# Where the weights of a transformer's second half are loaded in a fused eight-core kernel

## The chip, the cores and the metric

The kernel runs on all 8 cores of one Trainium2 chip, one batch row per core, with no exchange between cores. The metric is the device time in microseconds of the slowest core. Times of other executions of the same program lie within about 0.15% of each other here.

## The reference

Four layers, each an attention and a feed-forward part, act on x: 8 rows of 512 tokens and 128 channels, float32. Each part is wrapped the same way, here for one part of layer l:

```
h = layernorm(x) * (1 + scale) + shift        # scale, shift, gate from silu(c) @ wmod
x = x + gate * part(h)
```

The parts, in order: layer 0, a linear attention and a feed-forward layer in which 64 small experts each pick one token of every 16 (`inner = relu(sel @ f1 + bias)`, `inter = inner @ f2`: the **routed experts**, whose second product is the **down product**); layer 1, a recurrent attention whose state decays token by token (the **decay attention**) and a top-2 layer of 8 experts; layer 2, a causal softmax attention with 16 heads and a top-2 layer of adapters over a shared feed-forward part; layer 3, a softmax attention with 8 heads whose values are summed over heads (so the kernel sums the columns of Wv once), and a block that works on the 63 highest-scored tokens of each row. "Second half" is layers 2 and 3.

## The kernel before

Everything stays in on-chip memory: X is held as 128 channels (partitions) by 512 tokens, and each engine has a program of its own that runs through all layers in a fixed order (`first_pe`, `second_pe` and so on for TensorE, likewise for ScalarE, VectorE and GpSimd). Engines are kept in step by counting semaphores: `at(name, n)` is the count at which the n-th event of that name has happened, and `loaded(engine, group)` makes an engine wait until all DMAs of a group have landed (16 per DMA). Where TensorE would be idle, short products of zeros are put in (`warm`, L391) to keep its clock up.

SyncE (SP) issues nearly all DMAs. Its program is written out by hand in `_(sync)`, from L2289 on. First it issues every group of the dictionary `loads` in order, 34 DMAs (L2293): x, the columns of small vectors, the modulation weights, the weights of layers 0 and 1, and then the groups a2_in, wide_in, f2_in_w, a3_in and f3_in for layers 2 and 3. Then it waits until the 128 down products of layer 0 are done (`f0_down`, TensorE L587), and loads choose_bits (1152 KB, into the memory of the routed experts' weights, L2296) and eight fills of an image in HBM (1024 KB, L2301 and L2303). Next come the copies with which the attention of layer 2 gathers its operands (`pairs_sync`), when its parts are made, then the mask, the copies for layer 3 and the output.

Who waits for the groups named in the change:

- wide_in holds Wv of layer 3 (128 x 1024, 4-byte elements, 512 KB), its bias (4 KB) and a table `earlier` (224 KB). VectorE waits for it in `row_sums_dve` (L2282), between the last update of X in layer 0 (`add_to_x`, L449) and the layernorm of the decay attention; it makes the row sums at L2283 and L2284. The layernorm's own work on VectorE begins at L438. VectorE waits for the group again at L1959, near the end.
- a2_in holds the weights of the attention of layer 2 (192 and 64 KB) and the constants from "causal" to "iota" (425 KB); a3_in holds 128 KB. GpSimd waits for both in `a1_pool` (L979, L980), ahead of 12 small products on these weights (L986 to L988), which TensorE uses in `qk_fold_pe` (L999, L1001) after the decay attention. Others wait for a2_in at the start of the attention of layer 2.
- f2_in_w (`turned`, 1728 KB) is waited for by TensorE at L1604, and f3_in (192, 64, 256 and 256 KB) at L1834.

The layer of routed experts on TensorE is `f0_pe`: logits, transposes and selection (L546 to L561), 64 up products (L568), 128 down products in four blocks of 32 (L587), each block behind a bias add on VectorE (L653) and a ReLU on ScalarE (L618), then turns (L595) and a product that puts the tokens back (L603). The decay attention ends with the update of X at L964, which brings `ln_x1` to 6.

Of the kernel before, what the change touches and what calls it, by code (L numbers as in the profile page):

```python
# [7 lines left out]
I32 = mybir.dt.int32  # L8
# [221 lines left out]
def build(nc, d, out):  # L230
    with ExitStack() as ctx:
        def sb(name, shape, dt=F32):
            return ctx.enter_context(nc.sbuf_tensor(name, shape, dt))
# [3 lines left out]
        def sem(name):  # L237
            name = PLACE.get(name, (name,))[0]
            if name not in sems:
                sems[name] = ctx.enter_context(nc.semaphore(name))  # L240
            return sems[name]
# [15 lines left out]
        earlier = sb("earlier", [128, 896], BF16)  # L257
# [83 lines left out]
        wv3_wide, bv3_row = spare[:, 6144:7168], spare2[0:1, 896:1920]  # L341
# [11 lines left out]
        def at(name, n=None):  # L353
            n = PER.get(name, 1) if n is None else n
            return (PLACE[name][1] if name in PLACE else 0) + n
# [5 lines left out]
        def half_of(v):  # L361
            return slice(v * (T // 2), v * (T // 2) + T // 2)
# [1810 lines left out]
        def const_part(first, last):  # L2173
            a, b = CONST_AT[first][0], sum(CONST_AT[last])
            return const[:, a:b], d["const"][:, a:b]

        maw2 = d["L1_attn_time_maa_w2"]
        loads = {
            "x_in": [(X[:], d["x"])],
            "columns_in": [(columns[:], d["columns"])],  # L2180
            "wmod0_in": [(wmod[:, 0], d["wmod"][:, 0])],
            "a0_in": [(wkv0[:], d["kv0"]), (wq0[:], d["L0_attn_Wq"]), const_part("same16", "group8")],
            "wmod_in": [(wmod[:, 1:4], d["wmod"][:, 1:4])],
            "f0_up_in": [(ctl[:], d["controller"]), (f1, d["L0_ffn_f1"].rearrange("d n s f -> d (n s) f"))],
            "f0_down_in": [(f2, d["f0_down"])],
            "a1_in": [(w1mix[:], d["L1_attn_time_maa_w1"]), (w2mix[:], maw2[0:4].rearrange("s d c -> (s d) c")), (w2mix4[:], maw2[4]),
                      (dw1[:], d["L1_attn_time_decay_w1"]), (dw2[:], d["decay_out"]), (w5[:], d["rkvgo"]), const_part("sum_in", "level")],
            "spreads_in": [(spreads[:].bitcast(I32), d["spread"])],
            "f1_in_w": [(gw1[:], d["L1_ffn_gate_w"]), (w1s[:], d["L1_ffn_w1"].rearrange("e d h -> d e h")),
                        (w3s[:], d["L1_ffn_w3"].rearrange("e d h -> d e h")), (w2s[:], d["f1_down"])],  # L2190
            "a2_in": [(wqkv2[:], d["L2_attn_w_qkv"]), (wout2[:], d["L2_attn_w_out"]), const_part("causal", "iota")],
            "wide_in": [(wv3_wide, d["L3_attn_Wv"]), (bv3_row, d["bv3_row"]), (earlier[:].bitcast(I32), d["earlier"])],
            "f2_in_w": [(turned[:], d["f2_turned"])],
            "a3_in": [(wqk3[:], d["qk3"])],
            "f3_in": [(wqkv4[:], d["qkv4"]), (wo4[:], d["L3_ffn_wo"]), (w14[:], d["L3_ffn_w1"]), (w24[:], d["L3_ffn_w2"].rearrange("(f p) d -> p f d", p=128))],
# [6 lines left out]
        }  # L2202

        def loaded(engine, group):
            engine.wait_ge(sem(group), 16 * len(loads.get(group, [None])))

        def prep():
            seen["prep"] += 1
# [80 lines left out]
        @block.sync  # L2289
        def _(sync):  # L2290
            for group, copies in loads.items():
                for dst, src in copies:
                    sync.dma_start(dst, src).then_inc(sem(group), 16)  # L2293

            sync.wait_ge(sem("f0_down"), at("f0_down"))
            sync.dma_start(choose_bits, d["stack_const"]).then_inc(sem("choose_in"), 16)  # L2296
            for which in range(2):
                for n, slot in enumerate((MAX_SLOT[8], 7)):
                    to = image[8][which].rearrange("(h s r) n -> s h r n", h=2, s=8)[slot]
                    rest = d["fill_rows"][0, which * (1 - n)].rearrange("(h r) n -> h r n", h=2)  # L2300
                    sync.dma_start(to, rest).then_inc(sem("image_rest"), 16)  # L2301
                for n, slot in enumerate((MAX_SLOT[16], 7)):
                    sync.dma_start(image[16][which][128 * slot:128 * slot + 128], d["fill_rows"][1, which * (1 - n)]).then_inc(sem("image_rest"), 16)  # L2303
            sync.wait_ge(sem("image_rest"), 128)
            pairs_sync(sync, 8, 0)
            sync.wait_ge(sem("ln_x2"), at("ln_x2", 2))
            sync.dma_start(msk, d["mask"].rearrange("(t p) c -> p t c", p=128)).then_inc(sem("mask_in"), 16)
            pairs_sync(sync, 16, 1)
            for v in range(2):
                sync.wait_ge(sem("x_done"), at("x_done", v + 1))  # L2310
                sync.dma_start(out[:, half_of(v)], X2[:, half_of(v)]).then_inc(sem("x_saved"), 16)
            sync.wait_ge(sem("x_saved"), 32)
# [106 lines left out]
```

## Time and profile before

| | |
|---|---|
| median of 3 runs | 348.88 us (348.53 to 349.05) |
| the profiled execution | 347.91 us, its slowest core's span 346.1 us (core 5) |
| spans of the cores | 339.1 to 346.1 us |
| TensorE busy (matmul) | 319.2 us, 92% of the span |
| VectorE, ScalarE, GpSimd busy | 199.7, 150.8 and 33.7 us |
| chain that ended last | TensorE 69%, VectorE 19%, ScalarE 7%, "issue" 4%, DMA 1% |
| transferred | 22.58 MB in 14367 packets |

The span runs from a core's first to its last instruction; the time around it (1.8 us here) is launch and end. A span is cut into 40 slices on the page, 8.65 us each. "Issue" is time in which an engine waited for nothing that the profile shows. PEclk is the clock granted to TensorE as a share of its full speed. Queue q1 carries the DMAs that SP issues; q8 and q14 are marked "instruction".

### The profile page before, as it was taken

Reading aid. Unit: us, or ns where it says so; the run is one execution under the profiler, and the core shown is the slowest. Engines: PE = TensorE matmul, PEld = TensorE weight load, DVE = VectorE, ACT = ScalarE, POOL = GpSimd, SP = SyncE. Lnnn points to the kernel's source line nnn. Section 1 sums busy time; section 2 is a strip of 40 time slices with the busy share of each in tenths; the row PEclk is TensorE's granted clock in tenths of the full one; section 3 lists DMA queues with packets and bytes.
Section 4 is the critical chain, followed back from the end, with each engine's and each line's share of the span. In section 5 each row is a group of like instructions: output and inputs, shape, how many; then the busy total and the mean of one; then the engine's idle time right before and its main releaser. Section 6 shows DMA issues by size and latency. Waiting matters only on the chain.

```text
span 346.1 us, 5966 instructions; the slowest of 8 cores (339.1 to 346.1 us)
## 1 busy us (share of the span) xinstructions
PE 319.2 (92%) x2381; PEld 184.7 (53%) x2381; DVE 199.7 (58%) x543; ACT 150.8 (44%) x259; POOL 33.7 (10%) x74
## 2 busy tenths in 40 slices
PE   6899979999898999798899999999998999998996
PEld 4677679548773465333234643446643222777773
DVE  2644624476665756868781367653559750357763
ACT  2323241437343463466786324222735677231131
POOL 5000004000000007113232000000030000000000
PEclk9899987899999899989999999999999999999999
DMA  7998946000000006600000300000342000000000
GB/s 165 313 319 243 292 163 222 39 2 2 6 0 1 0 2 182 183 2 1 2 1 2 121 0 1 2 0 0 86 137 83 0 2 1 2 1 0 2 0 32
DMA packets 14367, 22.58 MB, mean 65 GB/s; under 512 B 3799, under 2 KB 11961, under 8 KB 13626
## 3 DMA queue, kind: packets, MB, share of 16 engines
q1 hardware_dynamic: 14048, 22.04, 21.6%
q8 instruction: 19, 0.31, 0.4%
q10 hardware_dynamic: 290, 0.14, 0.2%
q14 instruction: 10, 0.08, 0.1%
HBM read 18.77 MB, written 4.46 MB: 67 GB/s over the span
## 4 chain that ended last, share of the span: by engine, by line
PE 69%; DVE 19%; ACT 7%; issue 4%; DMA 1%; DVEq 0%; ACTq 0%
PE banks L1395 9%; PE banks L391 7%; PE banks L1422 4%; PE banks L411 3%; DVE banks L1533 3%; PE banks L1377 3%; PE banks L415 3%; PE banks L1342 3%; PE banks L1617 2%; PE banks L1618 2%; DVE small L1536 2%; PE banks L587 2%; DMA const<-in_const 1%; ACT rstd L428 1%; PE banks L603 1%
## 5 line engine op out<-in xcount | busy, mean ns | idle before, releaser
L391 PE MATMUL banks<-zerosb_wide,zerosb 128*128 128x256 bf16 x502 | 67.8, 281 | 1.3 <-POOL zerosb_wide L2336 1.3
L391 PEld LDWEIGHTS banks<-zerosb_wide,zerosb 128*128 128x128 bf16 x502 | 49.3, 102 | 17.8 <-issue 7.0
L1466 ACT ACTIVATE wide<-banks 128x1024 f32<-128x1024 f32 (+3 forms) x48 | 38.5, 811 | 12.7 <-PE banks L1377 11.7
L1395 PE MATMUL banks<-wide 128*64 128x512 f32 (+3 forms) x192 | 41.3, 520 | 0.0
L1533 DVE CUSTOM_DVE_ANT_0 banks<-banks,const 128x128 f32<-128x128 f32 (+3 forms) x64 | 30.3, 516 | 10.0 <-PE banks L1422 9.8
L1422 PE MATMUL banks<-tiles 128*128 128x512 bf16 (+4 forms) x96 | 26.3, 334 | 5.5 <-DVE small L1533 3.5
L1536 DVE TENSOR_REDUCE small<-banks 128x1 f32<-128x512 f32 x32 | 20.4, 686 | 6.3 <-PE banks L1422 6.2
L1422 PEld LDWEIGHTS banks<-tiles 64*128 64x128 bf16 (+1 forms) x96 | 7.8, 94 | 29.0 <-DVE small L1533 13.5
L1377 PE MATMUL banks<-tiles 128*128 128x512 bf16 (+4 forms) x96 | 21.7, 329 | 0.8 <-ACT tiles L1477 0.7
L425 ACT ACTIVATE sq<-banks 128x256 f32<-128x256 f32 x18 | 6.9, 385 | 32.8 <-PE banks L411 32.5
L1395 PEld LDWEIGHTS banks<-wide 128*64 128x64 f32 x192 | 10.2, 138 | 15.1 <-issue 12.9
L1499 POOL TENSOR_SCALAR_AFFINE_SELECT wide<-wide 128x256 f32<-128x256 f32 x32 | 13.0, 407 | 35.9 <-ACT wide L1466 35.9
L438 DVE TENSOR_TENSOR sq<-banks,rstd 128x256 f32<-128x256 f32 x14 | 5.3, 420 | 14.9 <-ACT rstd L431 14.9
L1519 DVE COPY sq<-banks 32x512 f32<-32x512 f32 x4 | 2.8, 690 | 18.3 <-PE banks L1395 18.3
L1488 POOL TENSOR_TENSOR wide<-state,const 128x1024 f32<-128x1024 f32 x2 | 4.7, 2358 | 74.0 <-ACT state L1241 74.0
L415 PE MATMUL banks<-sq,const 128*128 128x256 f32 x36 | 11.7, 456 | 0.1
L1476 ACT ACTIVATE tiles<-banks 2x512 bf16<-2x512 f32 x12 | 7.1, 589 | 10.5 <-PE banks L1406 10.4
L411 PE MATMUL banks<-X,const 128*128 128x256 f32 x28 | 9.5, 471 | 1.6 <-DMA const<-in_const 1.4
L1377 PEld LDWEIGHTS banks<-tiles 64*128 64x128 bf16 (+1 forms) x96 | 5.9, 95 | 9.5 <-issue 3.2
L428 ACT ACTIVATE rstd<-banks,const 128x256 f32<-128x256 f32 x18 | 8.3, 476 | 4.2 <-PE banks L415 4.2
L1702 ACT ACTIVATE wide<-banks 128x512 f32<-128x512 f32 x8 | 4.8, 598 | 12.2 <-PE banks L1618 12.2
L1342 PE MATMUL banks<-tiles,f 128*128 128x512 bf16 x36 | 9.2, 381 | 0.2
(466 smaller groups left out, 552.6 us busy)
## 6 DMA issues: line engine op xcount, KB each, us to landing
tiles<-image SPq DMA_DIRECT2D x20, 128.0 KB, 2.9
f<-in_L_ffn_f SPq DMA_DIRECT2D x1, 2048.0 KB, 16.4
f<-in_f_down SPq DMA_DIRECT2D x1, 2048.0 KB, 21.6
turned<-in_f_turned SPq DMA_DIRECT2D x1, 1728.0 KB, 13.1
wide<-in_wmod SPq DMA_DIRECT2D x1, 1152.0 KB, 9.7
f<-in_stack_const SPq DMA_DIRECT2D x1, 1152.0 KB, 7.2
wide<-in_mask SPq DMA_DIRECT2D x1, 1024.0 KB, 5.0
image<-tiles SPq DMA_DIRECT2D x4, 192.0 KB, 3.1
```

The lines of the kernel that those rows point to most:

```text
L391: nc.tensor.matmul(ps[place["bank"]][:, 0:256], zerosb[:], zerosb_wide[:], start=True, stop=True)
L411: nc.tensor.matmul(b[v], k("center"), src[:, half_of(v)], start=True, stop=True).then_inc(sem(f"ln_mean{th}"), 1)
L415: nc.tensor.matmul(b[2 + v], mean_m, s[:, half_of(v)], start=True, stop=True).then_inc(sem(f"ln_var{th}"), 1)
L428: nc.scalar.activation(r[:, half_of(v)], b[2 + v], ACT.Ln, bias=k("eps")[:, 0:1]).then_inc(sem(f"ln_log{th}"), 1)
L1342: i = nc.tensor.matmul(ps[bank], choose[:, j, which, 2 * a + unit, :], parts[a][which][j], start=(j == 0), stop=(j == 2))
L1377: i = nc.tensor.matmul(banks[:, t_banks(t).start + half, o:T], k_stack[s][r, 128 * j:128 * j + 128], q_stack[s][r, o:T], start=True, stop= ...
L1395: i = nc.tensor.matmul(ps[PV_BANK][64 * half:64 * half + 64, o:T], values[:, c:c + 64], exps[:, ring(v).start + half, o:T], start=v % (ste ...
L1422: nc.tensor.matmul(ps[S_BANK[half]][:, 0:L], q_stack[s][r, 128 * i:128 * i + 128], k_stack[s][r, 0:L], start=True, stop=True, tile_positio ...
L1466: nc.scalar.activation(exps[:, ring(t), o:T], banks[:, t_banks(t), o:T], ACT.Exp).then_inc(sem("att_exp"), 1)
L1499: nc.gpsimd.affine_select(exps[:, ring(t), o:o + 128], exps[:, ring(t), o:o + 128], [[0, 2], [1, 128]], ALU.is_ge, 0.0, base=0, channel_mu ...
L1533: nc.vector.tensor_tensor_reduce(ps[S_BANK[half]][:, 0:L], ps[S_BANK[half]][:, 0:L], k("causal")[:, T - L:T], 1.0, -3.0e38, ALU.add, ALU.m ...
L1536: nc.vector.tensor_reduce(top, ps[S_BANK[half]], AX.X, ALU.max).then_inc(sem("att_max"), 1)
```

## The change

The five groups leave `loads` and become `loads_late`. SP issues wide_in, a2_in and a3_in (7 DMAs, 740 + 681 + 128 = 1549 KB) once the down products of the routed experts are done, ahead of choose_bits and the fills. It issues f2_in_w and f3_in (5 DMAs, 2496 KB) after the fills have landed and once `ln_x1` has come to 6. The waits of the other engines stay as they are, and so do all destinations in memory.

```diff
--- before.py
+++ after.py
@@ -2188,8 +2188,11 @@
             "spreads_in": [(spreads[:].bitcast(I32), d["spread"])],
             "f1_in_w": [(gw1[:], d["L1_ffn_gate_w"]), (w1s[:], d["L1_ffn_w1"].rearrange("e d h -> d e h")),
                         (w3s[:], d["L1_ffn_w3"].rearrange("e d h -> d e h")), (w2s[:], d["f1_down"])],
+        }
+
+        loads_late = {
+            "wide_in": [(wv3_wide, d["L3_attn_Wv"]), (bv3_row, d["bv3_row"]), (earlier[:].bitcast(I32), d["earlier"])],
             "a2_in": [(wqkv2[:], d["L2_attn_w_qkv"]), (wout2[:], d["L2_attn_w_out"]), const_part("causal", "iota")],
-            "wide_in": [(wv3_wide, d["L3_attn_Wv"]), (bv3_row, d["bv3_row"]), (earlier[:].bitcast(I32), d["earlier"])],
             "f2_in_w": [(turned[:], d["f2_turned"])],
             "a3_in": [(wqk3[:], d["qk3"])],
             "f3_in": [(wqkv4[:], d["qkv4"]), (wo4[:], d["L3_ffn_wo"]), (w14[:], d["L3_ffn_w1"]), (w24[:], d["L3_ffn_w2"].rearrange("(f p) d -> p f d", p=128))],
@@ -2202,7 +2205,7 @@
         }
 
         def loaded(engine, group):
-            engine.wait_ge(sem(group), 16 * len(loads.get(group, [None])))
+            engine.wait_ge(sem(group), 16 * len(loads.get(group, loads_late.get(group, [None]))))
 
         def prep():
             seen["prep"] += 1
@@ -2292,7 +2295,13 @@
                 for dst, src in copies:
                     sync.dma_start(dst, src).then_inc(sem(group), 16)
 
+            def load_late(groups):
+                for group in groups:
+                    for dst, src in loads_late[group]:
+                        sync.dma_start(dst, src).then_inc(sem(group), 16)
+
             sync.wait_ge(sem("f0_down"), at("f0_down"))
+            load_late(("wide_in", "a2_in", "a3_in"))
             sync.dma_start(choose_bits, d["stack_const"]).then_inc(sem("choose_in"), 16)
             for which in range(2):
                 for n, slot in enumerate((MAX_SLOT[8], 7)):
@@ -2302,6 +2311,8 @@
                 for n, slot in enumerate((MAX_SLOT[16], 7)):
                     sync.dma_start(image[16][which][128 * slot:128 * slot + 128], d["fill_rows"][1, which * (1 - n)]).then_inc(sem("image_rest"), 16)
             sync.wait_ge(sem("image_rest"), 128)
+            sync.wait_ge(sem("ln_x1"), at("ln_x1", 6))
+            load_late(("f2_in_w", "f3_in"))
             pairs_sync(sync, 8, 0)
             sync.wait_ge(sem("ln_x2"), at("ln_x2", 2))
             sync.dma_start(msk, d["mask"].rearrange("(t p) c -> p t c", p=128)).then_inc(sem("mask_in"), 16)
```

## Rows read from the trace of the kernel before

**Rows 1.** The page, 40 equal slices of core 5's span: GB/s of the transfers

```profile
GB/s 165 313 319 243 292 163 222 39 2 2 6 0 1 0 2 182 183 2 1 2 1 2 121 0 1 2 0 0 86 137 83 0 2 1 2 1 0 2 0 32
```

**Rows 2.** Table of cores: span and mean granted clock

```profile
core 2: 339.7 us, clock 1.000
...
core 4: 343.8 us, clock 0.973
core 5: 346.1 us, clock 0.970
core 6: 345.0 us, clock 0.975
```

**Rows 3.** Chain of waits, core 5: start us, us, what

```profile
43.81 1.17 PE banks L587 x33
44.98 1.50 issue
46.48 4.58 PE banks L587 x95
```

**Rows 4.** Timeline, L587 after the stop: cores 6, 4, 2 in this order

```profile
47.12 5.38 PE L587 MATMUL banks<-wide,f 128*64 128x64 f32 x95 [2.71 <-issue]
...
47.53 3.02 PE L587 MATMUL banks<-wide,f 128*64 128x64 f32 x95 [1.87 <-issue]
...
46.83 3.02 PE L587 MATMUL banks<-wide,f 128*64 128x64 f32 x95 [1.22 <-issue]
```

**Rows 5.** Core 5: instructions started (columns PE, PEld); queues in 40.2-44.1, 44.1-44.4, 76.8-77.0, 95.5-118 us

```profile
0.00:40.22 40.22, 35.10 (x208) 24.84 (x209) 20.72 (x62) 11.25 (x24) 6.19 (x17) 0.96 0.91 263
...
0.00:76.90 76.90, 69.11 (x589) 50.51 (x589) 37.51 (x89) 23.81 (x45) 9.84 (x31) 0.91 0.66 198
0.00:81.40 81.40, 73.61 (x713) 53.97 (x715) 40.77 (x98) 27.52 (x52) 9.84 (x31) 0.92 0.62 187
...
q1 hardware_dynamic: 113, 1.25, 102.5%
...
q8 instruction: 1, 0.02, 19.3%
...
q8 instruction: 1, 0.02, 34.1%
...
q14 instruction: 1, 0.01, 0.1%
```

**Rows 6.** Windows, core 5: stretch, us, busy (x) PE PEld DVE ACT POOL, PEclk, DMA, GB/s

```profile
44.00:47.00 3.00, 1.50 (x46) 1.42 (x45) 0.16 (x1) 2.29 (x3) 0.00 (x0) 0.94 0.88 292
47.00:51.10 4.10, 4.10 (x90) 4.02 (x87) 1.06 (x2) 1.04 (x1) 0.00 (x0) 0.62 0.22 71
...
58.30:63.00 4.70, 4.70 (x16) 3.41 (x15) 3.21 (x4) 1.25 (x3) 0.00 (x0) 0.50 0.21 70
```

**Rows 7.** Timeline of SP's queue, core 5: issues

```profile
28.33 3.02 SPq L2293 DMA_DIRECT2D w2s<-in_f_down  x1
...
34.56 0.43 SPq L2293 DMA_DIRECT2D turned<-in_f_turned  x1
```

**Rows 8.** DMA issues, core 5: KB, us from issue to landing

```profile
turned<-in_f_turned SPq DMA_DIRECT2D x1, 1728.0 KB, 13.1
...
f<-in_stack_const SPq DMA_DIRECT2D x1, 1152.0 KB, 7.2
...
w2s<-in_f_down SPq DMA_DIRECT2D x1, 256.0 KB, 5.9
```

**Rows 9.** Timeline: SP released and row sums on core 2; X update on core 5

```profile
49.87 0.33 SPq L2296 DMA_DIRECT2D f<-in_stack_const  x1
...
57.43 1.22 DVE L2283 TENSOR_REDUCE wv<-wide 128x128 f32<-128x1024 f32 x1
...
60.29 0.76 DVE L438 TENSOR_TENSOR sq<-banks,rstd 128x256 f32<-128x256 f32 x2 [0.52 <-ACT rstd L431]
...
98.01 0.92 DVE L964 SCALAR_TENSOR_TENSOR X<-banks,mods,X 128x256 f32<-128x256 f32 x2 [0.46 <-PE banks L815]
```

## Prediction

> **What bounds the kernel now.** I read the page first. TensorE is busy almost everywhere, so time can only come from places where it stands still or runs slow. The page's slices show the transfers: close to full bandwidth (up to 319 GB/s) from the start to about 48 us, and a second burst at 52 to 60 us [rows 1]. Next the table of cores: the slowest, core 5, takes 346.1 us, core 2 only 339.7 us, with the same work; the difference goes with the granted clock, 0.970 against 1.000 [rows 2]. What follows must explain both.
>
> Then the chain of waits of core 5. In the routed experts' down products (128 matmuls at L587) TensorE does 33, stops for 1.50 us with the label "issue" (nothing that the profile shows is being waited for), and does the other 95 [rows 3]. The timeline of other cores has the same stop, after the same 33rd matmul: 2.71 us on core 6, 1.87 on core 4, 1.22 on core 2 [rows 4]. A stop at the same instruction that differs in length is not a data dependence: the vectors it multiplies were made, since the chain names no other engine.
>
> The DMA view says what it is. Each core fetches TensorE's instructions in blocks of 16 KB on its own queue q8. By counts of TensorE instructions started (matmuls plus weight loads), a block is fetched on core 5 at 76.9 us (589 + 589 = 1178 started) and one at 81.4 us (713 + 715 = 1428), with the queues empty: one is asked for every 250 or so. Three blocks before 1178 is some 420, and that count (208 + 209 = 417) is reached at 40.2 us. But from 40.2 to 44.1 us the queues carry the bulk loads alone (113 packets at 102.5% of the 16 engines), and the block goes out only between 44.1 and 44.4 us [rows 5]. It is 4 us late; TensorE runs out of instructions at 44.98 us and goes on at 46.48 us. So the stop is an instruction block behind bulk loads, and those loads are of the second half, used after 100 us at the earliest.
>
> It costs twice. In the stretch 44 to 47 us TensorE is busy only 1.50 of 3.00 us, and the granted clock in the next stretch is 0.62, a mix of its levels 1.2 and 2.4 GHz [rows 6]; core 2, with the shortest stop, has 1.000 over its whole span [rows 2]. Hence the remaining 95 matmuls take 4.58 us on core 5 and 5.38 on core 6, against 3.02 on cores 2 and 4 [rows 3, 4].
>
> **The change, part by part.**
>
> *Removed from the first run: 12 DMAs, 4045 KB.* The last load that stays there, w2s, is issued at 28.33 for 3.02 us and lands 5.9 us later, at 37.3 us at the latest [rows 7, 8]. The block wanted at 40.2 us finds idle queues. After going out at 44.1 to 44.4 it let TensorE run on at 46.48, some 2.3 us later [rows 3, 5]; from 40.2 that is 42.5 us, ahead of the 44.98 at which it is missed. The stop goes whole, and TensorE keeps its activity, so I expect the clock at 1.00 there. Gain by core: core 5, 1.50 + (4.58 - 3.02) = 3.06 us; core 6, 2.71 + (5.38 - 3.02) = 5.07 us; core 4, 1.87 us; core 2, 1.22 us. What is late next: ScalarE's second ReLU, which on core 2 ends as the third block of matmuls would begin; a few tenths at most, and I count zero.
>
> *Moved batch 1: wide_in, a2_in, a3_in, 7 DMAs, 1549 KB, once the down products are done.* SP issues them in about 0.4 us each, 3 us in all [rows 7], ahead of choose_bits and the image fills (2176 KB), which are wanted by the attention after 128 us. Two engines wait for this batch. VectorE waits for wide_in ahead of its row sums (L2283): on core 2 SP is released at 49.87 and the row sums start at 57.43, 7.56 us later, and VectorE has 0.52 us of idle time behind them, so 8.1 us are to be had [rows 9]. wide_in is 740 KB and first in the queue. Nearest row: 1152 KB issued into an idle queue land in 7.2 us [rows 8]. With 0.8 us for the two issues ahead of its last DMA that gives at most 8.0 us for the larger transfer; 740 KB in proportion are 4.6 + 0.8 = 5.4. Cost zero, bounded above by 0.5 us. Queued behind that wait on VectorE are the row sums and the next layernorm's L438, which TensorE would wait for. GpSimd waits for a2_in and a3_in before its 12 small products; they end 3 us later, near 60 us, and TensorE wants them at 100 us. The next block but one (asked for one block before 1178, at some 925 started) meets the batch, as it meets the second burst today; it is not missed before the count is 1178, which is past 70 us [rows 5], when the queues are empty again. Cost zero; without that cover it would be a stop of 1.2 to 2.7 us as now [rows 4].
>
> *Moved batch 2: f2_in_w and f3_in, 5 DMAs, 2496 KB, once X of the decay attention is done (the update at 98.01 us [rows 9]).* SP's next work is the gathering of the attention's parts, after 128 us, and at 318 GB/s plus a landing time of 2 to 3 us the batch is in by 109 us; first use is the adapters' products after 198 us. The expert layer computes beside it from weights already there. No block of TensorE falls between 95.5 and 118 us; one of 8 KB for another engine does (q14) [rows 5], and can be late as that of TensorE was, but in the fast stretches those engines issue far fewer instructions per microsecond. Cost zero; if one ran dry, 1 to 3 us.
>
> *The sum.* If only this place changes, core 5 ends at 346.1 - 3.06 = 343.0, core 4 at 343.8 - 1.87 = 341.9, core 6 at 345.0 - 5.07 = 339.9 [rows 2 to 4]. Core 5 has another slow stretch of its own, 58.3 to 63 us at clock 0.50 [rows 6], up to 2.35 us of work; core 2, at clock 1.000, doesn't have it, so it hangs on how the times fall, and may go when they shift. So the slowest core gains 3.1 to 4.2 us, being then core 5 or core 4. The profiled execution (347.91 us around its 346.1 us span) is 0.97 us under the median of 348.88, so the median's slowest core has probably lost more at such places; I take 4.0 us, near the upper of the two. 348.88 - 4.0 = 344.9 us.
>
> **The Trainium skill against this.** The trace has TensorE stop for 1.2 to 2.7 us at an instruction block held up by loads [rows 4, 5]. "Runtime: NRT & Kernel Launch", section on instruction fetch mechanics, says of TensorE that its instruction memory holds 128 KiB, 2048 instructions, and that the cost of crossing a block is mostly hidden. By that rule a block 4 us late could not be missed, the stop would have another cause, and the change would bring nothing: 348.9 us. "DMA: Bandwidth & Descriptors", rules for kernel authors, speaks against the change too: issue a DMA early and wait on it late. By that rule alone the early loads are free and the late ones a risk, so no gain (348.9 us) or (c) below; the trace puts a price on the early ones, the 1.50 us stop and the slow matmuls behind it [rows 3, 6].
>
> **The rivals.**
> (a) *The stop stays, since something else makes it.* For it: the label is only "issue". Against: the same matmul on every core, and the block going out just before TensorE resumes [rows 4, 5]. Time 348.9, within 0.2%. Chance 0.05.
> (b) *The stop goes, but a slow stretch comes elsewhere.* Low clocks differ between cores that do the same work: core 4 has a mean of 0.973 though its down products ran at full speed [rows 2, 4]. A new one of the price of core 5's (1.56 us), or a smaller gain because the slowest core was the one with a short stop (1.87 us), gives 346.4 to 347.0 us. Chance 0.14.
> (c) *VectorE waits for wide_in.* It decides from 8.1 us after SP's release on. If the transfers shared the engines instead of landing in order, wide_in would land with all that is queued after it: 3725 KB at 318 GB/s, 12 us, plus 2 for landing, 14 us: 6 us late, on the chain into the layernorm and the next attention, with a clock drop behind it (1.6 us). Net 348.9 - 4.0 + 7.6 = 352.5, slower. For it: the block on q8 did get stuck behind such loads. Against: landings in the first run follow the order of issue, w2s at 5.9 us although 1728 KB were issued behind it at 34.56 us, which took 13.1 [rows 7, 8]. Chance 0.05.
> (d) *The second batch starves an engine in the expert layer*, a small loss with a clock drop; it still leaves a gain of 1 us or less. Chance 0.02.
>
> **How the numbers follow.** Main case 0.74, around 344.9. Its own range: 348.88 - 5.07 and up to 1.4 more if core 5's second slow stretch is typical of the slowest core, 342.4; upward to 346.2 where the median core gains like core 5 and finds VectorE's 0.5 us. For 8 in 10 I include most of (b): 342.4 to 347.0. A measurement of this kernel tells about 0.2% (0.7 us) from no change: faster 0.74 + 0.14 + 0.01 = 0.89; same 0.05 + 0.01 = 0.06; slower 0.05.
>
> **What would show it.** In the profile after: no idle time "issue" inside L587 on any core, all 128 matmuls in about 4.2 us; clock 1.00 in the 10 us from 44 us on; bandwidth near zero between 37 and 48 us, a burst of some 12 us after it and one of 8 to 10 us near 95 us; VectorE's row sums still straight behind the X update; q8 with as many blocks. Wrong would be: the stop still there with idle queues (a), L2283 idle on wide_in (c), idle "issue" of VectorE or ScalarE near 104 us (d), or the stop gone on all cores and the slowest core still above 345 us (b).

## The result, and the profile after

The changed kernel is faster: the ratio to the kernel before is 0.9857, 95% interval 0.9818 to 0.9897, about 343.7 us against the 348.67 us of the median before. The bare median of its six runs, 359.26 us, isn't used, because in four of them two cores of one die ran at a mean clock near 0.90, as they did in 3 of 29 executions of the kernel before in a later series, so the ratio rests on the other two. The six executions of the kernel before lie between 346.96 and 349.05 us, 0.6% apart. Timed once more later, unaltered (last experiment), it gave 0.9881 (0.9843 to 0.9919). So 4 to 5 us are gained; 4.0 had been forecast, 344.9 us in a range of 342.4 to 347.0.

The profiled execution took 343.88 us. Of the table of cores, four rows:

```profile
core 0: 338.1 us, clock 0.990
...
core 4: 342.2 us, clock 0.975
core 5: 338.5 us, clock 0.990
core 6: 341.5 us, clock 0.975
```

Core 5, the slowest before, is 7.6 us shorter; core 4, which has taken its place, only 1.6 us, and core 6 3.5 us [rows 2]. The page, GB/s in 40 slices of core 4's span (8.55 us each):

```profile
GB/s 161 322 306 234 2 92 249 98 13 4 4 173 127 2 62 149 160 0 1 2 1 2 123 0 1 2 0 0 159 100 51 0 2 1 2 1 0 2 0 33
```

The first run of loads ends in the fourth slice instead of the sixth [rows 1]; the fifth, where the routed experts' products are, is empty, and two bursts have come, at 47 to 62 us and near 100 us. The timeline of TensorE in the down products, core 4 (all eight cores have this row, with 3.95 us to the hundredth):

```profile
43.30 3.95 PE L587 MATMUL banks<-wide,f 128*64 128x64 f32 x128 [0.38 <-ACT wide L618]
```

Before it was 33 products, a stop (1.22 to 2.71 us on the cores of [rows 3, 4], up to 2.98 us on core 3) and 95 more in 3.02 to 5.38 us; now 128 in one piece. (The profile has two matmuls for each product that the program issues at L568 and at L587, 128 for 64 in both; "products" are the profile's matmuls from here on.) The chain of waits of core 4 has them so too, with the turns and the product that puts the tokens back behind them:

```profile
43.30 3.97 PE banks L587 x128
47.27 0.02 issue
47.29 1.04 DVE wide L657
48.33 0.14 issue
48.47 1.95 PE banks L595 x16
50.41 4.11 PE banks L603 x32
```

The windows of core 4 (columns as in [rows 6]):

```profile
44.00:47.00 3.00, 3.00 (x111) 3.00 (x107) 1.08 (x1) 2.67 (x4) 0.00 (x0) 1.00 0.03 5
47.00:50.00 3.00, 2.55 (x29) 2.19 (x25) 1.46 (x2) 1.03 (x2) 0.00 (x0) 1.00 0.30 81
...
53.00:56.50 3.50, 3.50 (x18) 3.01 (x18) 1.90 (x3) 0.00 (x0) 0.00 (x0) 0.51 0.89 222
56.50:60.00 3.50, 3.50 (x12) 2.45 (x11) 1.31 (x2) 1.98 (x6) 2.20 (x10) 0.51 1.03 303
```

TensorE is busy for all of 44 to 47 us (on core 5 before, 1.50 of 3.00), and the granted clock is 1.00 from 44 to 50 us; core 5 had 0.94 and behind it, from 47.0 to 51.1 us, 0.62 [rows 6]. But from 53 to 60 us the clock of core 4 is 0.51, one of its two levels, 1.2 GHz. Core 5 had such a stretch at 58.3 to 63 us [rows 6]. It hasn't lost it, as its own window shows, but it is shorter and comes earlier:

```profile
53.00:56.50 3.50, 3.50 (x16) 2.80 (x15) 2.40 (x4) 0.30 (x1) 0.34 (x2) 0.51 1.01 318
```

Cores 3 and 7 have a clock of 0.75 or 0.76 in both windows. So four cores are slow somewhere between 53 and 60 us, where before only core 5 was, between 57 and 64 us.

SP's queue and the DMA issues, core 4:

```profile
47.28 0.34 SPq L2301 DMA_DIRECT2D wide<-in_L_attn_Wv  x1
...
50.28 0.43 SPq L2305 DMA_DIRECT2D f<-in_stack_const  x1
...
95.25 0.34 SPq L2301 DMA_DIRECT2D turned<-in_f_turned  x1
```

```profile
turned<-in_f_turned SPq DMA_DIRECT2D x1, 1728.0 KB, 9.1
...
f<-in_stack_const SPq DMA_DIRECT2D x1, 1152.0 KB, 10.8
```

choose_bits land 3.6 us later after issue than before [rows 8], behind the new batch, and nobody waits. The instructions behind the waits for the first batch, VectorE's and GpSimd's on core 4 and the layernorm's on core 0:

```profile
55.48 1.22 DVE L2286 TENSOR_REDUCE wv<-wide 128x128 f32<-128x1024 f32 x1
...
57.70 0.37 POOL L986 TENSOR_SCALAR f<-wqkv,mods 128x128 f32<-128x128 f32 x1 [6.34 <-DMA wqk<-in_qk]
```

```profile
57.26 0.76 DVE L438 TENSOR_TENSOR sq<-banks,rstd 128x256 f32<-128x256 f32 x2 [0.52 <-ACT rstd L431]
```

The row sums have no idle time ahead of them on any core, so wide_in is in time. By how much is on record too, in the trace's landings (the last rise of the group's semaphore): on core 4 wide_in is in at 51.90 us, 4.6 us after its first issue and 3.6 us ahead of the row sums; on the eight cores it takes 4.2 to 5.1 us, and 2.8 to 3.6 us are left. The 0.52 us ahead of L438 are as before [rows 9] on cores 0, 1, 2 and 6; on the four cores whose clock falls they are 1.6 to 2.3 us. GpSimd waits 6.34 us, is done at 60.6 us, and TensorE first uses its work at 97.2 us (L999).

**Where the time went.** Take the stage of the routed experts from the start of the update of X ahead of it (L449) to the start of the one behind it, as two rows of each core's timeline give it:

| core | 0 | 1 | 2 | 3 | 4 | 5 | 6 | 7 |
|---|---|---|---|---|---|---|---|---|
| before, us | 33.91 | 34.03 | 31.19 | 34.49 | 31.84 | 33.61 | 35.09 | 31.92 |
| after, us | 29.73 | 29.73 | 29.78 | 30.02 | 30.36 | 30.14 | 29.73 | 30.19 |

The gain is 1.4 to 5.4 us by core, 3.3 on the mean. The spread of 3.9 us between cores that do the same work has shrunk to 0.6. In the next stretch, up to the update near 115 to 123 us, most cores of either kernel take 61.6 to 61.9 us; core 5 took 64.8 before, and after it is core 4 that takes 64.8 and cores 3, 5 and 7 that take 62.8 to 62.9: the falls of the clock from 53 us on give back 1.1 to 3.1 us on four cores.

### The profile page after: what moved, and what is told of

It reads as the page before. It is cut to its first block, busy times and chain, and to the rows that moved or that the text cites. A ratio compares the mean times of both kernels' runs of the same rounds, so it can differ in the third digit from the quotient of the medians.

```text
span 342.2 us, 5960 instructions; the slowest of 8 cores (338.1 to 342.2 us)
## 1 busy us (share of the span) xinstructions
PE 316.9 (93%) x2375; PEld 183.1 (54%) x2381; DVE 199.6 (58%) x543; ACT 150.5 (44%) x259; POOL 33.6 (10%) x74
## 4 chain that ended last, share of the span: by engine, by line
PE 69%; DVE 19%; ACT 7%; issue 3%; DMA 1%; DVEq 0%; ACTq 0%
PE banks L1395 10%; PE banks L391 8%; PE banks L1422 4%; PE banks L411 3%; DVE banks L1533 3%; PE banks L1377 3%; PE banks L415 3%; PE banks L1342 2%; PE banks L1617 2%; PE banks L1618 2%; DVE small L1536 2%; PE banks L603 1%; ACT rstd L428 1%; DMA const<-in_const 1%; PE banks L587 1%
## 5 line engine op out<-in xcount | busy, mean ns | idle before, releaser
L1422 PE MATMUL banks<-tiles 128*128 128x512 bf16 (+4 forms) x95 | 26.0, 333 | 5.7 <-DVE small L1533 3.5
L1377 PE MATMUL banks<-tiles 128*128 128x512 bf16 (+4 forms) x94 | 21.3, 328 | 1.0 <-ACT tiles L1477 0.7
L438 DVE TENSOR_TENSOR sq<-banks,rstd 128x256 f32<-128x256 f32 x14 | 5.3, 419 | 14.8 <-ACT rstd L431 14.8
L1533 DVE DVE_READ_ACCUMULATOR2_ANT small<- 128x1 f32 x64 | 9.0, 141 | 0.0
```

The costliest lines, as they stand in the source:

```text
L1377: i = nc.tensor.matmul(banks[:, t_banks(t).start + half, o:T], k_stack[s][r, 128 * j:128 * j + 128], q_stack[s][r, o:T], start=True, stop= ...
L1422: nc.tensor.matmul(ps[S_BANK[half]][:, 0:L], q_stack[s][r, 128 * i:128 * i + 128], k_stack[s][r, 0:L], start=True, stop=True, tile_positio ...
L1533: nc.vector.tensor_tensor_reduce(ps[S_BANK[half]][:, 0:L], ps[S_BANK[half]][:, 0:L], k("causal")[:, T - L:T], 1.0, -3.0e38, ALU.add, ALU.m ...
```

## The experiments

Theory A is that of the prediction: blocks of TensorE's instructions, fetched on queue q8, are held up by the bulk loads. Rival B: the bulk traffic itself stops or slows TensorE at a given time, whatever instruction it is at. Rival C: the gain comes from what the loads do at their late places, not from their absence in the first run. Later ones ask what the clock adds, and how near the late loads are to costing something.

For the lateness of a block I count the instructions that TensorE has started (matmuls and weight loads). I take 426, 682 and 938, 256 apart, as the counts at which the blocks of this stage are asked for; lateness is the time from that count to the block's start on q8. These counts are an estimate: the earliest start of each in any run here is at 437, 686 and 948, and the later blocks aren't evenly spaced (1178, 1434 and 1733 on core 5 of the changed kernel). Being wrong by 15 instructions would move every lateness by about 0.2 us. In the kernel before, the block of 426 went out 3.3 (core 2), 3.9 (core 4), 4.0 (core 5) and 5.1 us (core 6) late, and the stops were 1.22, 1.87, 1.50 and 2.71 us [rows 3, 4]. After, it is 0.3 to 0.6 us late.

**Only the second batch late** (wide_in, a2_in and a3_in back in the first run).

```diff
+            "a2_in": [(wqkv2[:], d["L2_attn_w_qkv"]), (wout2[:], d["L2_attn_w_out"]), const_part("causal", "iota")],
+            "wide_in": [(wv3_wide, d["L3_attn_Wv"]), (bv3_row, d["bv3_row"]), (earlier[:].bitcast(I32), d["earlier"])],
+            "a3_in": [(wqk3[:], d["qk3"])],
         }
 
         loads_late = {
...
             sync.wait_ge(sem("f0_down"), at("f0_down"))
-            load_late(("wide_in", "a2_in", "a3_in"))
```

> Only f2_in_w and f3_in (2496 KB) are moved; wide_in, a2_in and a3_in (1549 KB) stay in the first run. Theory A (an instruction block of TensorE, asked for at 39 to 41 us, stands behind the loads): the first run now ends 5 us later than with all moved, about 39 to 42 us, so the block is late by 0 to 2 us and TensorE has about 4.7 us until it is missed: no stop in L587 or under 0.5 us, 128 matmuls in about 4 us, ratio to the kernel before 0.983 to 0.990. Theory B (the traffic of 31 to 49 us slows the engines beside it, in proportion to its bytes): 62% of the gain, ratio 0.991, stops shorter but present on all cores.

Ratio 0.9854 (0.9805 to 0.9904): the whole gain. The block was 0.4 to 1.1 us late, L587 in one piece of 3.95 us on all cores. Taking 62% of the bytes out of the way is enough; the first batch needn't have been moved.

**Only the first batch late** (f2_in_w and f3_in back in the first run).

```diff
+            "f2_in_w": [(turned[:], d["f2_turned"])],
+            "f3_in": [(wqkv4[:], d["qkv4"]), (wo4[:], d["L3_ffn_wo"]), (w14[:], d["L3_ffn_w1"]), (w24[:], d["L3_ffn_w2"].rearrange("(f p) d -> p f d", p=128))],
         }
 
         loads_late = {
...
             sync.wait_ge(sem("image_rest"), 128)
-            sync.wait_ge(sem("ln_x1"), at("ln_x1", 6))
-            load_late(("f2_in_w", "f3_in"))
```

> Only wide_in, a2_in and a3_in (1549 KB) are moved; f2_in_w and f3_in stay in the first run, which then ends near 44 us instead of 49. Theory A: the block is asked for at 39 to 41 us in the middle of the loads and goes out 3 to 5 us late: stops of 0.5 to 3 us in L587 stay on most cores, and the clock falls on some; ratio 0.993 to 1.000. Theory B: 38% of the gain, ratio 0.9945, with stops shortened in proportion. The rows that tell are the time at which the block goes out and the length of the stop.

Ratio 0.9896 (0.9849 to 0.9942). The expectation was missed, in both ways: it is a larger part of the gain than 38%, and three of eight cores stop, not most. The timelines of cores 0, 2 and 4 in this order:

```profile
46.32 3.02 PE L587 MATMUL banks<-wide,f 128*64 128x64 f32 x95 [0.95 <-issue]
...
45.55 4.57 PE L587 MATMUL banks<-wide,f 128*64 128x64 f32 x95 [1.50 <-issue]
...
46.14 3.02 PE L587 MATMUL banks<-wide,f 128*64 128x64 f32 x95 [0.17 <-issue]
```

The lateness tells when there is a stop. The block was 3.3 us late on core 0 (stop 0.95), 3.8 on core 2 (1.50), 2.5 on core 4 (0.17), and 0.5 to 2.3 on the others, which have no stop above 0.13 us. So the stop is the lateness less about 2.3 us (2.0 to 2.5 on the eight cores before), and bytes in the first run only matter while the lateness is over that. It fits the gains of the two halves (1.5% and 1.0%), which add up to more than that of the whole.

**The block's boundary moved by 30 instructions** (15 short products of zeros ahead of it, loads as before).

```diff
                 warm("ln x_in")
+                for _ in range(7):
+                    nc.tensor.matmul(ps[7][:, 0:8], zerosb[:], zerosb_wide[:, 0:8], start=True, stop=True)
...
             warm("f0 1")
+            for _ in range(8):
+                nc.tensor.matmul(ps[7][:, 0:8], zerosb[:], zerosb_wide[:, 0:8], start=True, stop=True)
```

> The kernel before with all loads in the first run, and 15 small products of zeros (128x8) more, 7 at the very start and 8 while TensorE waits for VectorE's choice (f0 1), so 30 instructions more lie ahead of L587 and the block is asked for some 3 us earlier, in the slow products of L561. Theory A: it goes out about 4.5 us after it is asked for, near 41 us, and is there before the count at which it is missed: the stop in L587 goes or is under 0.5 us though the loads are unchanged; ratio 0.985 to 0.991. Theory B (traffic): nothing changes, ratio 1.000 to 1.003 with the 15 products.

The expected time was missed: 1.0026 (0.9991 to 1.0061), no gain. I had placed the asking wrongly; the block was still asked for within the up products, 4.2 to 5.4 us late. But the place of the stop answers. Core 0:

```profile
44.26 0.77 PE L591 MATMUL banks<-wide,f 128*64 128x64 f32 x18 [0.38 <-ACT wide L622]
46.73 3.42 PE L591 MATMUL banks<-wide,f 128*64 128x64 f32 x110 [1.70 <-issue]
```

On all eight cores it came after the 18th down product instead of the 33rd, 15 products earlier for 15 products more. The stop is tied to the count of instructions: with the 30 added ones it comes after 689 of them, as in the kernel before.

**The boundary moved far** (39 warm products cut in two, 78 instructions more, loads as before).

```diff
-            for _ in range(WARM.get(key, 0)):
-                nc.tensor.matmul(ps[place["bank"]][:, 0:256], zerosb[:], zerosb_wide[:], start=True, stop=True)
+            split = 2 if key in ("a0 0", "a0 1", "a0 2", "ln1.2 mean 0") else 1
+            for _ in range(split * WARM.get(key, 0)):
+                nc.tensor.matmul(ps[place["bank"]][:, 0:256 // split], zerosb[:], zerosb_wide[:, 0:256 // split], start=True, stop=True)
```

> The kernel before, all loads in the first run. The zero products of four early places (39 of 128x256) are each split into two of 128x128: the same columns, 78 more instructions ahead of L587. The shift of 30 instructions moved the stop to the 18th product of L587 but the block was still asked for inside L568, so it was late all the same; 78 put the asking ahead of the slow products of L561, near 34 to 36 us, some 4 to 5 us earlier, and the place at which it is missed to the end of L568, only 1.6 us earlier. Theory A (late block): out near 39 to 41 us, no stop or one under 1 us, ratio to the kernel before 0.985 to 0.993 though the traffic is unchanged. Theory B (traffic slows the engines by itself): stop and ratio stay, 1.000 to 1.004.

Ratio 1.0041 (1.0014 to 1.0067): missed again, and for a reason worth having. Core 5:

```profile
43.31 0.36 PE L569 MATMUL banks<-wide,f 128*64 128x32 f32 x5 [0.89 <-issue]
43.45 2.11 PE L588 MATMUL banks<-wide,f 128*64 128x64 f32 x64
45.75 1.96 PE L588 MATMUL banks<-wide,f 128*64 128x64 f32 x58 [0.19 <-ACT wide L619]
50.96 0.45 PE L588 MATMUL banks<-wide,f 128*64 128x64 f32 x6 [3.25 <-issue]
```

The first block's stop shrank to 0 to 0.89 us and stands after the 123rd up product. The next block, asked for near 42 us, was now also late (2.8 to 6.6 us), and its stop of up to 3.25 us stands after the 122nd down product, where no kernel had one. The windows of core 5:

```profile
43.50:47.70 4.20, 4.01 (x127) 3.75 (x124) 1.76 (x2) 3.09 (x4) 0.00 (x0) 1.00 0.89 272
47.70:51.00 3.30, 0.05 (x3) 0.04 (x2) 0.00 (x0) 0.31 (x1) 0.00 (x0) 1.00 0.22 63
```

At 272 GB/s TensorE works at full speed, through the time in which it stopped before; it stands afterwards, while the traffic runs out. B is out.

The counts say it most sharply. The first stop of this run comes after 690 instructions and the second after 944. In the kernel before, with only the first batch late, and with the traffic put back, every stop comes after 689. And wherever TensorE stands, at either place and in any of these runs, it goes on 2.2 to 3.1 us after the late block has gone out on q8. Neither move of the boundary got the block out of the burst.

**The late loads kept, and the traffic put back** (all 12 DMAs also issued in the first run, under a semaphore of their own; SP waits for these copies ahead of the real ones).

```diff
+            for group, copies in loads_late.items():
+                for dst, src in copies:
+                    sync.dma_start(dst, src).then_inc(sem("first_copy"), 16)
...
             sync.wait_ge(sem("f0_down"), at("f0_down"))
+            sync.wait_ge(sem("first_copy"), 192)
```

> The changed kernel, and all 12 DMAs of the moved groups also in the first run (their first copies are used by nobody; the late ones are). Theory A and B alike: the traffic of 31 to 49 us is back, the block goes out 4 to 5 us late, stops of 1 to 3 us in L587, ratio 0.997 to 1.003. Theory C (the gain comes from where the loads land now, not from their absence in 31 to 49 us): ratio stays at 0.986.

Ratio 0.9978 (0.9948 to 1.0009). The block was 3.1 to 5.8 us late again and the stops were back after the 33rd product, 0.99 to 3.59 us, the longest on core 3 with the latest block (5.8 us):

```profile
49.34 5.39 PE L587 MATMUL banks<-wide,f 128*64 128x64 f32 x95 [3.59 <-issue]
```

With every late load in its new place the gain is gone: C is out.

**The stop alone, without traffic** (the changed kernel; TensorE held after its 32nd down product by a GpSimd fill of idle memory). The second version, whose diff stands here, holds it longer by one more fill; the first has neither the last two lines nor the 2 in the wait, but a 1.

```diff
+                    pe.wait_ge(sem("hold"), 2)
...
+            pool.wait_ge(sem("f0_act"), at("f0_act", 1))
+            nc.gpsimd.memset(turned[:, 0:24], 0.0).then_inc(sem("hold"), 1)
+            pool.wait_ge(sem("hold"), 1)
+            nc.gpsimd.memset(turned[:, 0:12], 0.0).then_inc(sem("hold"), 1)
```

> The changed kernel, with TensorE held before the second block of 32 down products until GpSimd has cleared 3072 columns of a buffer that is loaded later, which it begins once the first ReLU is done: a stop of about 2.4 us on all cores, at the place of the old one and with no load on the queues and no late block. If the clock falls because TensorE stood still (my theory), the next stretch shows a granted clock under 1.00 on most cores and the ratio to the kernel before is 0.995 to 1.003. If the clock fell because of the traffic or by chance, the stop costs only its 2.4 us: ratio 0.992 to 0.994, clock 1.00 behind it.

> As e6, with a second clearing of 1536 columns behind the first: a stop of 2.8 us instead of 1.47 us, with no load on the queues. e6 had the clock fall behind the stop on 4 of 8 cores. If the stop is what lets the clock fall, it falls on 7 or 8 cores now and the ratio to the kernel before is 0.998 to 1.006; if it is chance, on about half of them, 0.994 to 1.000.

The first held TensorE for 1.47 us on all cores, less than the 2.4 us that were meant. Timelines of cores 4 and 1:

```profile
47.18 3.02 PE L588 MATMUL banks<-wide,f 128*64 128x64 f32 x96 [1.47 <-POOL turned L976]
...
45.41 4.57 PE L588 MATMUL banks<-wide,f 128*64 128x64 f32 x96 [1.47 <-POOL turned L976]
```

and the windows of core 1 around it:

```profile
43.00:45.40 2.40, 0.93 (x32) 0.79 (x27) 0.13 (x1) 2.20 (x3) 2.35 (x1) 1.00 0.02 7
45.40:48.90 3.50, 3.49 (x66) 3.50 (x68) 1.04 (x1) 0.10 (x1) 0.00 (x0) 0.51 0.00 0
```

The queues are empty, yet the clock falls to 0.51 behind the stop, here and on cores 2, 5 and 6; cores 0, 3, 4 and 7, with the same stop, keep 1.00. The stage takes 31.44 to 31.50 us on the four that keep it and 32.98 to 33.55 on the four that don't, against about 29.7 without a stop: 1.7 us for the stop, another 1.5 to 2.1 for the clock. Ratio 0.9946 (0.9901 to 0.9991), 2 to 3 us above the changed kernel. The second held it for 2.91 us, and the clock fell on seven of the eight cores. Cores 5 and 6:

```profile
45.56 3.02 PE L588 MATMUL banks<-wide,f 128*64 128x64 f32 x96 [2.91 <-POOL turned L978]
...
48.12 5.39 PE L588 MATMUL banks<-wide,f 128*64 128x64 f32 x96 [2.91 <-POOL turned L978]
```

The stage takes 32.88 us on core 5, which keeps its clock, and 34.14 to 35.25 on the others, as on the slower cores of the kernel before. The total is that of the kernel before, too: 1.0017 (0.9993 to 1.0041). One stop of TensorE of 2.9 us, with what the clock does behind it, gives back all that the change gained. The stops of the kernel before are shorter, 1.22 to 2.98 us and 2.2 on the mean of the cores. An estimate on the line between the two versions (0.9946 at 1.47 us, 1.0017 at 2.91) gives 0.998 for that, so stop and clock account for the gain but for some 0.2%, which the intervals don't tell from nothing.

**How near wide_in is to costing something.** Three orders of the batch, the changed kernel otherwise; the first puts wide_in behind everything:

```diff
-            load_late(("wide_in", "a2_in", "a3_in"))
+            load_late(("a2_in", "a3_in"))
             sync.dma_start(choose_bits, d["stack_const"]).then_inc(sem("choose_in"), 16)
...
+            load_late(("wide_in",))
             sync.wait_ge(sem("image_rest"), 128)
```

> The changed kernel with wide_in issued last of its batch, behind a2_in, a3_in, choose_bits and the fills (2985 KB). Transfers land in the order of issue at about 300 GB/s: wide_in lands 12 to 14 us after SP's release, against 8.1 us that VectorE and the layernorm leave. Row sums (now L2286) wait 4 to 6 us, TensorE with them, and the clock may fall behind it: ratio to the kernel before 0.998 to 1.008. If wide_in had landed late in the changed kernel already, or if transfers shared the engines evenly, the order would not matter: ratio 0.986.

Ratio 1.0453 (1.0418 to 1.0487), 15.7 to 19.6 us of waiting by core instead of the few expected. Core 4:

```profile
68.75 1.22 DVE L2286 TENSOR_REDUCE wv<-wide 128x128 f32<-128x1024 f32 x1 [15.71 <-DMA earlier<-in_earlier]
...
72.58 1.97 PE L691 MATMUL banks<-hp,dw 128*64 128x512 f32 x2 [15.38 <-DVE hp L443]
```

```profile
55.00:60.00 5.00, 2.20 (x21) 1.72 (x19) 0.00 (x0) 2.69 (x6) 0.00 (x0) 1.00 0.58 168
60.00:65.00 5.00, 0.00 (x0) 0.00 (x0) 0.00 (x0) 0.00 (x0) 0.00 (x0) 0.65 0.13 57
65.00:70.00 5.00, 0.00 (x0) 0.00 (x0) 1.25 (x2) 0.00 (x0) 0.00 (x0) 0.50 0.07 26
```

While TensorE stands, the DMA share is 0.13 and 0.07: 2.1 and 1.1 of the 16 engines at work, at 57 and 26 GB/s. So I suspected the fills. The other two orders put wide_in third (a2_in, a3_in, wide_in, then choose_bits) and between choose_bits and the fills:

```diff
-            load_late(("wide_in", "a2_in", "a3_in"))
+            load_late(("a2_in", "a3_in", "wide_in"))
```

```diff
-            load_late(("wide_in", "a2_in", "a3_in"))
+            load_late(("a2_in", "a3_in"))
             sync.dma_start(choose_bits, d["stack_const"]).then_inc(sem("choose_in"), 16)
+            load_late(("wide_in",))
```

> The changed kernel with wide_in issued behind a2_in and a3_in (809 KB), ahead of choose_bits and the fills. With landing in the order of issue and some 300 GB/s wide_in lands 7 to 8.5 us after SP's release, against the 8.1 us that VectorE and the layernorm leave: wait of VectorE between 0 and 1 us, ratio to the kernel before 0.984 to 0.990. A ratio above 0.993 would say that the changed kernel sits at the edge of this wait.

> The changed kernel with wide_in issued behind a2_in, a3_in and choose_bits (1961 KB), ahead of the fills. In e7 (behind the fills too, 2985 KB) VectorE waited 15.7 us instead of the 4 to 6 expected, with 50 GB/s on the queues at the end. If the fills are to blame (they are spread over few of the 16 engines and hold those up), wide_in lands here 10 to 12 us after the release, VectorE and the layernorm wait 2 to 4 us, ratio 0.993 to 1.003. If the bytes ahead are to blame, the wait is two thirds of that of e7, about 10 us, ratio 1.02 to 1.03.

| order on core 4 | first issue, us | bytes up to wide_in | row sums start, us | wide_in in after first issue | mean of 8 cores | ratio |
|---|---|---|---|---|---|---|
| first, as changed | 47.28 | 740 KB | 55.48, no wait | 4.6 | 4.6 | 0.9857 (0.9818 to 0.9897) |
| third | 48.92 | 1549 KB | 59.80, waited 3.05 | 10.9 | 9.6 | 0.9956 (0.9927 to 0.9985) |
| behind choose_bits | 47.01 | 2701 KB | 59.34, waited 4.38 | 12.3 | 13.4 | 1.0090 (1.0057 to 1.0124) |
| behind the fills | 45.52 | 3725 KB | 68.75, waited 15.71 | 23.2 | 25.4 | 1.0453 (1.0418 to 1.0487) |

In the changed kernel VectorE doesn't wait, so its row gives the landing; in the others it waits for the landing. Third place already costs: 0.55 to 3.05 us of waiting on the six cores with a mean clock of 0.97 or more, where 0 to 1 was expected. Behind choose_bits it is 3.90 to 7.11 us by core, and the ratio lies between what was expected if the fills are to blame (0.993 to 1.003) and if the bytes are (1.02 to 1.03), nearer the first. So the change as made has the right order: 2.8 to 3.6 us are left with wide_in first, and 809 KB ahead of it use up more than that. On the mean of the cores those 809 KB add 5.1 us, the 1152 KB of choose_bits 3.7 and the 1024 KB of the fills 12.1. Each fill of the first image is cut as `"(h r) n -> h r n", h=2`, its outermost dimension 2 (those of the second have 128 rows outermost). "DMA: Bandwidth & Descriptors" of the Trainium skill, rules for kernel authors, says that an outermost dimension below 16 confines a DMA to at most that many engines. By that rule four of the eight fills run on two engines each, and the trace agrees (shares of 0.13 and 0.07 of 16). That wide_in waits behind them on those engines is my reading and isn't shown: the fills weren't recut, so their part is shown by place alone.

**Four more warm products behind the down products** (the kernel of the first experiment with `"f0 8": 10` instead of 6, ahead of the turns L595), against the fall of the clock near 54 us.

```diff
-    "f0 8": 6, ...
+    "f0 8": 10, ...
```

> As e1 (only the second batch late), with 10 instead of 6 products of zeros in the idle 0.45 us behind the down products. The low clock near 53 to 57 us that 4 of 8 cores showed in the changed kernel follows the narrow products of L603; if the idle time before them counts towards it, fewer cores fall and the ratio is 0.981 to 0.985; if not, as e1, 0.985 to 0.987.

Ratio 0.9890 (0.9838 to 0.9942), no better; the clock still fell between 53 and 61 us, on cores 2, 3, 4 and 6. What sets off that fall stays open.

**The changed kernel again**, with no edit.

> The changed kernel itself, unaltered, timed once more, since its ratio so far rests on few comparable runs. If its gain is the stop of TensorE at the start of the f0 stage (theory A), it is the same as before: ratio 0.983 to 0.989, about 343 to 345 us, no stop in the 128 narrow products of the f0 stage on any core, the block of instructions asked for near 40 us at most 1.1 us late. If a good part of the 0.9857 was a lucky draw of clock falls, the ratio lies nearer 0.992. Whatever it is, the other experiments are then read against both values.

Ratio 0.9881 (0.9843 to 0.9919), 344.78 us median of 6 runs against 348.31. No stop in L587, the block 0.4 to 1.1 us late. The clock fell near 53 to 58 us on six cores.

## Why the prediction was right, and where it wasn't

*The cause held.* A block of TensorE's instructions was held up by bulk loads: the stop goes with the loads and with half of them (first two experiments), comes back with the traffic, and moves by 15 products for 15 products. *The slack of the block* needs both parts of the prediction's working. It put 2.3 us between the block's going out and TensorE's going on (measured 2.2 to 2.7 on the eight cores), and the place where the block is missed 4.8 us behind the asking (40.2 to 44.98 us). The difference, 2.5 us, is how late a block can be for nothing, and the experiment with the first batch alone shows 2.3. That the two figures are nearly the same is chance. One reading was wrong: the moved loads aren't "used after 100 us at the earliest", since VectorE reads wide_in at 57.4 us [rows 9] and TensorE a2_in at 98.0 us (L999 on core 4); the prediction's own part on batch 1 counts with the first of these.

*The gain by core* was close: forecast 3.06, 5.07, 1.87 and 1.22 us for cores 5, 6, 4 and 2; the stage got shorter by 3.47, 5.36, 1.48 and 1.41. Core 4 is 0.4 short because a fall of the clock from 53 us on reaches into its last product L603 (4.28 us against 3.65 on core 0). That the stop costs twice was right, and the experiments price it: of 3.3 to 3.9 us for a stop of 1.5 us, the clock is 1.5 to 2.1.

*The spans were not.* Forecast 343.0, 341.9 and 339.9 us for cores 5, 4 and 6, measured 338.5, 342.2 and 341.5. The 7.6 us of core 5 are 0.8 ahead of the stage, 3.5 in it, 2.0 in the next stretch, where its slow stretch got shorter, and 1.4 behind that. Core 4 found a slow stretch at 53 to 60 us and lost 3.1 us by it, and core 6 found others after 134 us. So the mechanism of rival (b), a slow stretch elsewhere, happened; (b) as priced, 346.4 to 347.0, did not, since the slowest core of the kernel before carried such a stretch too (64.8 us where others take 61.7), and one replaces the other. The forecast "clock 1.00 in the 10 us from 44 us on" holds to 53 us.

*Batch 1 at no cost* held. wide_in was to take 5.4 us, at most 8.0, and took 4.2 to 5.1. What was too low is the price of more bytes: behind 809 KB it took 9.6 us on the mean of the cores, 5.1 more, where 318 GB/s would give 2.6. *Rival (c)* had the right shape and too low a price: "with all that is queued after it" was to be 14 us and gave 25.4 on the mean (23.2 on core 4); while TensorE waited there, the queues moved 26 to 57 GB/s and not 318. With wide_in behind the fills it is 364 us, not 352.5. *Batch 2 at no cost* held: the queues are empty from 107 us (109 forecast), and no engine stands for a fetch near 104 us.

*The two rules of the Trainium skill.* In the trace, TensorE stood at 344 + 345 = 689 instructions started (core 5, before), some 270 after the 417 at which its late block was wanted [rows 5]. In stretches of some 60 instructions a microsecond under full bandwidth, the late block cost up to 3.59 us. The Trainium skill, "Runtime: NRT & Kernel Launch", instruction fetch mechanics, has 2048 instructions on TensorE and a crossing that is mostly hidden; the measurement goes against it and decides. The second batch, loaded early, cost the whole 1.5%, and wide_in, with two groups ahead of it in the queue, up to 3.05 us of waiting. The Trainium skill, "DMA: Bandwidth & Descriptors", rules for kernel authors, says to issue a DMA early and to wait on it late; the wait for wide_in agrees, and for the second batch the measurement goes against it.

*Where luck came in.* The gain of the stage was worked out core by core and came true; the total was not. The slowest core went from 346.1 to 342.2 us, 3.9 us, but as the difference of two cores, each with a slow stretch that nobody could place. The 4.0 us were chosen inside 3.1 to 4.2 by a guess on such stretches, and the two measurements of the ratio give 5.0 and 4.1 us. That it came out so near is in part luck.

## What to carry to other kernels

Bulk loads that nobody wants soon weren't free here while TensorE ran many short instructions: a wait marked "issue" at the same instruction on every core, of differing length, with the fetch queue late beside it, is the sign. Take out of the way first the loads that are wanted last (2.5 MB here, the whole gain), until the block's lateness is under its slack; 1.5 MB didn't pay in full, and the whole 4 MB brought nothing more that the runs could tell. In a late batch the load with the nearest waiter goes first (809 KB ahead of it used up all its room), and transfers that run as slowly as these fills stay behind it.

## What the runs showed of the hardware

- A stop of TensorE of 1.47 us with idle queues was followed by a clock of 0.51 on four of eight cores, one of 2.91 us on seven of eight.
- TensorE stood after 689 instructions whenever the block asked for near 426 was too late, and after 944 when the next one was; it went on 2.2 to 3.1 us after the block had gone out.
- With the down products following at full speed, a block up to 2.3 us late cost at most 0.13 us; from there each microsecond of lateness was about one of stop, up to 3.59 us for one 5.8 us late.
- With 1024 KB of fills ahead of it as well, wide_in landed 12.1 us later on the mean of the cores, with the DMA share at 0.13 and 0.07 in the wait.
